# Second-layer bias of the edge network: from matmuls to ScalarE writes into PSUM, with tanh in two halves

## The chip, the cores and the metric

The kernel runs on one core of a Trainium2 chip. The metric is the device time of one execution in microseconds, as the median of several runs. The profile is one execution recorded by the hardware profiler; its span goes from the first to the last instruction.

## What is computed

Two graph layers over 3125 nodes of 256 features and 53125 edges. The change concerns the edge messages of the first layer:

```python
gate = sigmoid(silu(rbf @ W1 + b1) @ W2 + b2)   # rbf: 53125 x 64, gate: 53125 x 256
msg = gate * h[src]
aggr = segment_sum(msg, dst, num_segments=3125)
```

After it come a node update, a second layer with six steps of diffusion over the graph, and the output. They are untouched.

## The kernel before, in words

`prepare` loads the inputs, normalizes the nodes, counts the edges of each bucket of 125 nodes, and lays out the edge windows. A window is 128 edges (WIN) of one bucket; a turn is four windows (NW = 4), and there are 110 turns. `prepare` also loads the weights on ScalarE's DMA queue (lines 224 to 231): W1, W2, b1, and b2 into three rows of `b2r` (line 229). GpSimd clears the tile `b2p` (line 190).

`edge_messages` (lines 515 to 716) is one block in which each engine runs its own loop over the turns, as a software pipeline of depth 4: in step s an engine works on turn s (`back(0)`), s-1, s-2, s-3 and s-4. The helper `pipeline` (line 478) writes the first and last steps out and runs the rest in a loop with registers. `need` (line 472) is a wait that is left out where its value is zero. The order inside a step is the order of the code:

- SyncE (line 558): four loads of edge attributes per turn, once the transposes of two turns before are done.
- GpSimd (line 573): four indirect gathers of node rows `hg` per turn, into a ring of four turns (DEEP = 4). The first gather of a turn waits until the messages that used its buffer are done.
- TensorE: two transposes of the attributes (604); the sums of windows 0 and 1 of turn s-4, two products each (586, 588); the first layer of turn s-1, which multiplies two halves of 64 rows of the array (618); the second layer of turn s-2: first two bias products (628), one for each of the two PSUM banks of `psG`, which multiply a tile of ones with the bias in three bf16 parts and open the accumulation; then the products of windows 0 and 1 (594); the sums of windows 2 and 3 of turn s-4; the products of windows 2 and 3 (594). Each fp32 product is two instructions in the trace.
- ScalarE: copies the transposes to SBUF (647), makes the fp16 high half of the messages of turn s-3 (652), the two SiLUs of turn s-1 (658), and one tanh over all of `psG` of turn s-2 (664). The tanh waits for all the products of that turn, and TensorE's next bias products wait for the tanh (line 626).
- VectorE: adds the sums of turn s-4 into `t.sums` (685) in two pairs, with the low half of the messages of turn s-3 between (698); makes the one-hot mask of turn s-2 (705), waits for the gate and the gathered rows, and makes the messages (712). The sigmoid is written as (tanh(x/2) + 1) times half a row.

Before its loop VectorE splits the bias into three bf16 parts (`split_row`, line 673) and copies them into `b2p` (675).

The lines that set who may start when are these:

```python
need(pe, gate_ready, g.n)                                   # 626, before the bias products
start=True, stop=False)                                     # 629, the bias products open both banks
down(g, (2, 3)).then_inc(gate_done, 1)                      # 634
act.wait_ge(gate_done, g.n + 1)                             # 662
nc.scalar.activation(gate[:, :, :], psG[:, :, :], ACT.Tanh, scale=0.5).then_inc(gate_ready, 1)   # 664
dve.wait_ge(gate_ready, g.n + 1)                            # 708
```

Of the kernel before, what the change touches and what calls it, by code (L numbers as in the profile page):

```python
# [4 lines left out]
FP32 = mybir.dt.float32  # L5
FP16 = mybir.dt.float16
BF16 = mybir.dt.bfloat16
# [3 lines left out]
ACT = mybir.ActivationFunctionType  # L11
# [5 lines left out]
D = 256  # L17
# [10 lines left out]
NW = 4  # L28
# [76 lines left out]
def prepare(nc, t, x, src, dst, attr, in_order, h_dram, ids_dram, W1, b1, W2, b2):  # L105

    with ExitStack() as ctx:
        sb = lambda n, s, d: ctx.enter_context(nc.sbuf_tensor(n, s, d))
# [59 lines left out]
        @block.gpsimd  # L168
        def _(pool):

            pool.iota(t.cols_i[:, :], pattern=[[1, COLS]], base=0, channel_multiplier=0).then_inc(made, 1)
            pool.wait_ge(made, 1)
            pool.tensor_copy(t.cols_all[:, :], t.cols_i[:, :]).then_inc(made, 1)
            pool.tensor_copy(t.cols[:, :], t.cols_i[:, 0:128]).then_inc(made, 1)
            pool.memset(t.ident[:, :], 0.0).then_inc(made, 1)
            pool.memset(t.before[:, :], 1.0).then_inc(made, 1)
            pool.memset(t.ones[:, :], 1.0).then_inc(made, 1)
            pool.memset(t.ones_h[:, :], 1.0).then_inc(made, 1)
            pool.wait_ge(made, 7)
            pool.affine_select(out=t.ident[:, :], in_=t.ident[:, :], compare_op=ALU.not_equal, fill=1.0,  # L180
                               base=0, pattern=[[-1, 128]], channel_multiplier=1).then_inc(made, 1)

            pool.affine_select(out=t.before[:, :], in_=t.before[:, :], compare_op=ALU.is_gt, fill=0.0,
                               base=0, pattern=[[1, 128]], channel_multiplier=-1).then_inc(made, 1)
            pool.iota(t.place_i[:, :], pattern=[[0, 1]], base=0, channel_multiplier=1).then_inc(made, 1)
            pool.iota(start_i[:, :], pattern=[[IDW * GRP, IDC]], base=0, channel_multiplier=GRP).then_inc(made, 1)
            pool.wait_ge(made, 11)
            pool.tensor_copy(t.place[:, :], t.place_i[:, :]).then_inc(made, 1)
            pool.tensor_copy(start_f[:, :], start_i[:, :]).then_inc(made, 1)
            pool.memset(t.b2p[:, :, :], 0.0)  # L190
            pool.memset(t.sums[:, :, :], 0.0)
            pool.wait_ge(rows_at, 1)
            gather_ids(pool, t, raw, (src, dst), raw_in)
            pool.wait_ge(rows_ready, 1)
            pool.tensor_copy(t.group_row[:, :], row_f[:, 1, :])
            sort_gpsimd(pool)
# [25 lines left out]
        @block.scalar  # L222
        def _(act):
            for odd in range(2):
                act.dma_start(t.w1[odd * R:(odd + 1) * R, :], W1).then_inc(w_in, 16)
            act.dma_start(t.w2[:, :, :], W2.rearrange("(m p) n -> p m n", p=128)).then_inc(w_in, 16)
            act.dma_start(t.b1c[:, :], b1.rearrange("(m p) -> p m", p=128), allow_slow_non_contiguous=True).then_inc(w_in, 16)
            for r in range(3):
                act.dma_start(t.b2r[r:r + 1, :], b2.rearrange("(o n) -> o n", o=1)).then_inc(w_in, 16)
            for k, a in enumerate((src, dst)):  # L230
                act.dma_start(ids_dram[k:k + 1, :], a.rearrange("(o n) -> o n", o=1)).then_inc(ids_copied, 16)
            for c in range(CHUNKS):
                at = slice(c * XC, (c + 1) * XC)
                act.wait_ge(var_ready, c + 1)
                nc.scalar.activation(rstd[:, at], nmr[:, at], ACT.Sqrt).then_inc(std_ready, 1)
                act.wait_ge(norm_ready, c + 1)
                for n in range(c * XC, (c + 1) * XC):
                    last = nc.scalar.activation(hs[:, n, :], xs[:, n, :], ACT.Relu, bias=nmr[:, n:n + 1],
                                                scale=rstd[:, n:n + 1])
                last.then_inc(h_ready, 1)  # L240
                if c == 2:
                    act.wait_ge(rows_set, 1)
                    nc.scalar.copy(t.group_bucket[:, :], ps_row[:, 0, 0:NG]).then_inc(bucket_set, 1)
                    nc.scalar.copy(t.group_bucket_i[:, :], ps_row[:, 0, 0:NG])
            act.wait_ge(w_in, 7 * 16)

        @block.vector
        def _(dve):
# [223 lines left out]
def need(eng, sem, value):  # L472

    if not isinstance(value, int) or value > 0:
        eng.wait_ge(sem, value)
# [39 lines left out]
def edge_messages(nc, t, h_dram, attr, attr_in_order):  # L515

    with ExitStack() as ctx:
        sb = lambda n, s, d: ctx.enter_context(nc.sbuf_tensor(n, s, d))
        pb = lambda n, s: ctx.enter_context(nc.psum_tensor(n, s, FP32))
        sem = lambda n: ctx.enter_context(nc.semaphore(n))  # L520
        w1, w2, b1c, b2p = t.w1, t.w2, t.b1c, t.b2p
        b2w = sb("b2w", [3, 3, D], FP32)
        b2s = sb("b2s", [3, D], BF16)
        at = sb("attr_tile", [128, 2, NW, R], FP32)
        hg = sb("hg", [128, DEEP, NW, D], FP32)
        rT = sb("rT", [2 * R, 2, 2 * WIN], FP32)
# [1 line left out]
        gate = sb("gate", [128, NW, D], FP32)  # L528
# [5 lines left out]
        psH = pb("psH", [128, 2, 2, 2 * WIN])  # L534
        psG = pb("psG", [128, NW, D])
        psA = pb("psA", [128, BANKS, 512])
        names = ["chain", "b_split", "turned", "copied", "up_done", "hid_ready", "gate_done", "gate_ready",
                 "msg_ready", "high_ready", "low_ready", "hot_ready", "sum_done", "sum_added"]
        (chain, b_split, turned, copied, up_done, hid_ready, gate_done, gate_ready,
         msg_ready, high_ready, low_ready, hot_ready, sum_done, sum_added) = (sem("m_" + n) for n in names)  # L540
        rec_in = [sem("rec_in0"), sem("rec_in1")]
        hg_in = [sem(f"hg_in{q}") for q in range(DEEP)]
# [36 lines left out]
        def _(pe):  # L579
            bank_free = (0, 2 - NW, 3 - NW, 1)  # L580

            def add_up(g, windows):
                for j in windows:
                    bank = j % BANKS
                    need(pe, sum_added, g.n * NW + bank_free[j])
                    nc.tensor.matmul(psA[:, bank, 0:D + 1], hot[:, g.slot, j, :], msg_hi[:, g.slot, j, :],
                                     start=True, stop=False)
                    nc.tensor.matmul(psA[:, bank, 0:D], hot[:, g.slot, j, :], msg_lo[:, g.slot, j, :],
                                     start=False, stop=True).then_inc(sum_done, 1)

            def down(g, windows):
                for j in windows:
                    for m in range(2):
                        last = nc.tensor.matmul(psG[:, j, :], hid[:, g.slot, j % 2, m, j // 2 * WIN:(j // 2 + 1) * WIN], w2[:, m, :],  # L594
                                                start=False, stop=(j % 2 == 1 and m == 1))
                return last

            def step(back):
# [21 lines left out]
                    last.then_inc(up_done, 1)  # L620
                g = back(2)
                if g is not None:
                    if isinstance(g.n, int) and g.n == 0:
                        pe.wait_ge(b_split, 1)
                    pe.wait_ge(hid_ready, g.n + 1)
                    need(pe, gate_ready, g.n)
                    for half in range(2):
                        nc.tensor.matmul(psG[:, 2 * half:2 * half + 2, :].rearrange("p j d -> p (j d)"), t.ones_h[:, :],
                                         b2p[:, :, :].rearrange("p j d -> p (j d)"), start=True, stop=False)
                    down(g, (0, 1))  # L630
                if g4 is not None:
                    add_up(g4, (2, 3))
                if g is not None:
                    down(g, (2, 3)).then_inc(gate_done, 1)

            pipeline(pe, TURNS, DEPTH, step)
# [1 line left out]
        @block.scalar  # L638
        def _(act):
            act.preload_act_table(ACT.Silu)  # L640

            def step(back):
                g = back(0)
# [15 lines left out]
                    last.then_inc(hid_ready, 1)  # L659
                g = back(2)  # L660
                if g is not None:
                    act.wait_ge(gate_done, g.n + 1)
                    need(act, msg_ready, g.n)
                    nc.scalar.activation(gate[:, :, :], psG[:, :, :], ACT.Tanh, scale=0.5).then_inc(gate_ready, 1)  # L664

            pipeline(act, TURNS, DEPTH, step)

# [1 line left out]
        def _(dve):  # L669
            link = Link(dve, chain)  # L670
            v = nc.vector
            link(v.memset(msg_hi[:, :, :, D:D + 1], MSG_SCALE))
            split_row(nc, link, t, b2s, t.b2r, b2w)
            for j in range(2):
                v.tensor_copy(b2p[0:3, j, :], b2s[:, :]).then_inc(chain, 1)
            dve.wait_ge(chain, link.n + 2)
            dve.sem_inc(b_split, 1)

            def add(g, windows, buckets):
                for j in windows:  # L680
# [6 lines left out]
            def step(back):  # L687
# [15 lines left out]
                if g is not None:  # L703
# [1 line left out]
                    v.tensor_tensor(hot[:, g.slot, :, :], t.cols[:, 0:128].rearrange("p (o c) -> p o c", o=1).to_broadcast([128, NW, 128]),  # L705
                                    t.local_of[:, bass.ds(g.n * NW, NW)].rearrange("p (j o) -> p j o", o=1).to_broadcast([128, NW, 128]),
                                    ALU.is_equal).then_inc(hot_ready, 1)
                    dve.wait_ge(gate_ready, g.n + 1)
                    dve.wait_ge(hg_in[g.deep], (g.round + 1) * (16 * NW))
                    need(dve, high_ready, g.n)  # L710
                    need(dve, low_ready, g.n)
# [887 lines left out]
def gnn_kernel(nc, x, src, dst, attr, W1, b1, W2, b2, U1, c1, U2, c2, Win, bin_, Wout, bout, out):  # L1599
# [11 lines left out]
    t = Tables()  # L1611
    with ExitStack() as ctx:
# [19 lines left out]
        with ExitStack() as nodes:  # L1632
# [9 lines left out]
            t.w1 = sb("w1", [2 * R, D], FP32)  # L1642
            t.w2 = sb("w2", [128, 2, D], FP32)
            t.b1c = sb("b1c", [128, 2], FP32)
            t.b2r = sb("b2r", [3, D], FP32)
            t.b2p = sb("b2p", [128, 2, D], BF16)
            t.sums = sb("sums", [P, NT, D + 1], FP32)
            t.x1 = sb("x1", [P, NT, D], FP32)
            t.h = sb("h", [P, NT, D], FP32)
# [45 lines left out]
```

## Time and profile before

| | us |
|---|---|
| runs (3), median | 2169.12 |
| runs, lowest and highest | 2165.25, 2169.83 |
| profiled execution | 2166.05 |
| its span | 2164.4 |

A row of the timeline reads: start in us from the span's start, duration in us, engine, line of the kernel, operation, output from inputs with partitions x elements and type, count, and in brackets the idle time of the engine just before with what ended it. PE is TensorE's products and PEld its weight loads, DVE is VectorE, ACT ScalarE, POOL GpSimd, SPq SyncE's queue. "issue" is time in which an engine waited for nothing that the profile shows. Ends of products are modelled, and neighbouring products overlap in their records.

### The profile page before, as it was taken

To read this page: it belongs to the slowest core of one execution; us is meant where nothing else is said; L and a number is where in the kernel's file an instruction comes from. 1 tells how busy PE (TensorE), PEld (TensorE's weight loads), DVE (VectorE), ACT (ScalarE), POOL (GpSimd) and SP (SyncE) were. 2 spreads that over 40 slices of the span, in tenths; PEclk is the share of its full clock that TensorE was granted. 3 is DMA by queue.
4 is the path that set the end of the run, shared out by engine and by line. 5 is a ranking of instruction groups with operands and counts; after the bars stand their busy time and mean duration, and the time that the engine had idled before them with its cause. 6 is when DMAs were issued, how large, how long until landed. Compare 5 with 4: busy or idle time off the path is not lost. (4 is left out here: it accounts for less than half of the span.)

```text
span 2164.4 us, 47219 instructions
## 1 busy us (share of the span) xinstructions
PE 1896.6 (88%) x13486; PEld 1483.8 (69%) x13486; DVE 1162.7 (54%) x2993; ACT 819.9 (38%) x1783; POOL 700.5 (32%) x642
## 2 busy tenths in 40 slices
PE   2899999999999779635666689999999999999977
PEld 1677777777777567422222268888888888888864
DVE  7477777777777743429999943233222232332211
ACT  3455555555555423312233333333331333333201
POOL 4677777777777321346620000000000000000000
PEclk7899999999999889766789999999999999999988
DMA  6433433333333110321200010000011000000026
GB/s 166 106 108 104 108 106 107 106 106 108 107 106 106 45 17 2 79 56 48 71 24 0 0 31 1 2 1 1 2 31 49 13 1 2 1 1 2 10 51 154
DMA packets 170443, 115.90 MB, mean 54 GB/s; under 512 B 100908, under 2 KB 156150, under 8 KB 170318
## 3 DMA queue, kind: packets, MB, share of 16 engines
q1 hardware_dynamic: 142386, 51.98, 10.4%
q0 software_dynamic: 23936, 58.31, 9.6%
q10 hardware_dynamic: 4006, 4.03, 0.7%
q8 instruction: 78, 1.28, 0.2%
q14 instruction: 37, 0.30, 0.1%
HBM read 93.43 MB, written 21.23 MB: 53 GB/s over the span
## 5 line engine op out<-in xcount | busy, mean ns | idle before, releaser
L1286 PE MATMUL ps_term<-term,counts 125*128 125x256 f16 x7500 | 821.5, 273 | 11.9 <-DVEq L1318 11.9
L1286 PEld LDWEIGHTS ps_term<-term,counts 125*128 125x128 f16 x7500 | 734.4, 98 | 99.0 <-issue 11.8
L573 POOL DMA_INDIRECT hg<-h_nodes,src_of x440 | 524.5, 1192 | 161.8 <-issue 119.2
L594 PE MATMUL psG<-w,hid 128*128 128x256 f32 x1760 | 416.2, 379 | 0.0
L594 PEld LDWEIGHTS psG<-w,hid 128*128 128x128 f32 x1760 | 326.5, 190 | 51.7 <-issue 0.3
L1326 DVE SCALAR_TENSOR_TENSOR val<-ps_term,inv_deg,low_sum 125x128 f32<-125x128 f32 x300 | 105.2, 351 | 451.6 <-ACT low_sum L1298 430.3
L1091 PE MATMUL ps_count<-hot_key,hot_part 128*128 128x325 f16 x1000 | 188.3, 336 | 124.1 <-DVE hot_key L1155 123.4
L1091 PEld LDWEIGHTS ps_count<-hot_key,hot_part 128*128 128x128 f16 x1000 | 72.3, 106 | 240.0 <-DVE hot_key L1155 189.0
L1298 ACT ACTIVATE low_sum<-ps_term,inv_deg 125x128 f32<-125x128 f32 x300 | 110.1, 367 | 267.0 <-PE ps_term L1286 266.7
L685 DVE TENSOR_TENSOR sums<-sums,psA 125x257 f32 x440 | 184.4, 419 | 47.6 <-DVE sums L685 38.4
L712 DVE SCALAR_TENSOR_TENSOR msg<-gate,hg 128x1024 f32<-128x1024 f32 x110 | 136.0, 1237 | 121.5 <-ACT gate L664 121.5
L1105 ACT CAST counts<-ps_count 125x325 f32 (+1 forms) x250 | 94.3, 432 | 217.6 <-PE ps_count L1091 217.6
L664 ACT ACTIVATE gate<-psG 128x1024 f32<-128x1024 f32 x110 | 112.7, 1024 | 160.6 <-PE psG L594 160.6
L652 ACT ACTIVATE msg_hi<-msg 128x1024 f16<-128x1024 f32 x110 | 116.5, 1059 | 133.8 <-DVE msg L712 133.8
L1155 DVE TENSOR_SCALAR hot_key<-cols_h,key 128x625 f16<-128x625 f16 x500 | 164.3, 387 | 0.0
L698 DVE SCALAR_TENSOR_TENSOR msg_lo<-msg,msg_hi 128x1024 f16<-128x1024 f32 x110 | 134.9, 1226 | 25.7 <-ACT msg_hi L652 25.4
L1330 DVE TENSOR_TENSOR low_sum<-val,term 125x128 f32<-125x128 f32 x250 | 73.0, 292 | 134.1 <-ACT term L1303 134.1
L1303 ACT CAST term<-val 125x128 f32 (+1 forms) x250 | 74.4, 298 | 173.5 <-DVE val L1326 173.5
L658 ACT ACTIVATE hid<-psH,b1c 128x512 f32<-128x512 f32 x220 | 137.4, 675 | 3.3 <-PE psH L618 3.3
L1151 DVE TENSOR_SCALAR hot_part<-cols,part 128x128 f16<-128x128 f32 x500 | 134.8, 341 | 0.0
L1305 ACT ACTIVATE term<-low_sum 125x128 f32 (+1 forms) x250 | 77.3, 309 | 131.6 <-DVE low_sum L1330 131.6
L618 PE MATMUL psH<-rT,w 64*128 64x256 f32 x880 | 126.7, 407 | 0.0
(222 smaller groups left out, 1506.6 us busy)
## 6 DMA issues: line engine op xcount, KB each, us to landing
attr_tile<-in_edge_attr SPq DMA_DIRECT2D x440, 32.0 KB
hg<-h_nodes,src_of POOLq DMA_INDIRECT x440
x<-in_x SPq DMA_DIRECT2D x5, 560.0 KB
h_nodes<-h SPq DMA_DIRECT2D x5, 560.0 KB
x_nodes<-x SPq DMA_DIRECT2D x1, 2800.0 KB
y_nodes<-y ACTq DMA_DIRECT2D x5, 560.0 KB
ys<-y_nodes SPq DMA_DIRECT2D x10, 280.0 KB
y_scaled<-ys SPq DMA_DIRECT2D x10, 280.0 KB
```

The source lines that it names most:

```text
L573: pool.indirect_dma_start(out=hg[:, n % DEEP, j % NW, :], out_offset=None, in_=h_dram[:, :], in_offset=bass.IndirectOffsetOnAxis(ap=t.src_ ...
L594: last = nc.tensor.matmul(psG[:, j, :], hid[:, g.slot, j % 2, m, j // 2 * WIN:(j // 2 + 1) * WIN], w2[:, m, :], start=False, stop=(j % 2 = ...
L618: last = nc.tensor.matmul(psH[:, odd, m, :], w1[odd * R:(odd + 1) * R, m * 128:(m + 1) * 128], rT[odd * R:(odd + 1) * R, g.slot, :], start ...
L652: nc.scalar.mul(msg_hi[:, g.slot, :, 0:D], msg[:, :, :], MSG_SCALE / 2).then_inc(high_ready, 1)
L658: last = nc.scalar.activation(hid[:, g.slot, :, m, :], psH[:, :, m, :], ACT.Silu, bias=b1c[:, m:m + 1])
L685: v.tensor_tensor(at_b, at_b, psA[0:P, j % BANKS:j % BANKS + 1, 0:D + 1], ALU.add).then_inc(sum_added, 1)
L698: v.scalar_tensor_tensor(out=msg_lo[:, g.slot, :, :], in0=msg[:, :, :], scalar=MSG_SCALE / 2, in1=msg_hi[:, g.slot, :, 0:D], op0=ALU.mult, ...
L712: v.scalar_tensor_tensor(out=msg[:, :, :], in0=gate[:, :, :], scalar=1.0, in1=hg[:, g.deep, :, :], op0=ALU.add, op1=ALU.mult).then_inc(msg ...
L1091: last = nc.tensor.matmul(ps[g.slot][:, h, 0:(k1 - k0) * Q], hot_part[:, g.slot, j, :], hot_key[:, g.slot, j, k0 * Q:k1 * Q], start=(j == ...
L1151: last = v.tensor_scalar(hot_part[:, g.slot, j, :], t.cols[:, 0:128], part[:, bass.ds(g.n * PW + j, 1)], None, ALU.is_equal)
L1155: v.tensor_scalar(hot_key[:, g.slot, j, :], cols_h[:, :], key[:, bass.ds(g.n * PW + j, 1)], None, ALU.is_equal).then_inc(key_ready, 1)
L1286: last = nc.tensor.matmul(ps[m % SL][:, 0:2 * HALF], t.counts[0:P, n * N_NODES + k * P:n * N_NODES + k * P + 128], term[odd][:, k, :], sta ...
```

## The change

The bias is loaded once, broadcast to all 128 partitions. Four opening products (identity times W2) run once ahead of the loop, two in each bank of `psG`; they leave every column of both banks in the state in which a later product adds to what stands there. ScalarE then writes the bias into both banks, and again into each half as soon as it has read that half. All second-layer products add (`start=False`). The tanh is done in two halves of 512 columns, one per bank: the first waits for the products of windows 0 and 1 alone. After each half ScalarE waits for its own tanh and writes the bias for the next turn. TensorE waits for each half's bias before that half's products. VectorE waits for both halves of the gate.

```diff
@@ prepare
-            pool.memset(t.b2p[:, :, :], 0.0)
...
-            for r in range(3):
-                act.dma_start(t.b2r[r:r + 1, :], b2.rearrange("(o n) -> o n", o=1)).then_inc(w_in, 16)
+            act.dma_start(t.b2_all[:, :], b2.partition_broadcast(128)).then_inc(w_in, 16)
...
-            act.wait_ge(w_in, 7 * 16)
+            act.wait_ge(w_in, 5 * 16)
@@ edge_messages, TensorE
+            for j in range(NW):
+                last = nc.tensor.matmul(psG[:, j, :], t.ident[:, :], w2[:, 0, :], start=(j % 2 == 0), stop=(j % 2 == 1), skip_group_check=True)
+            last.then_inc(opened, 1)
+
...
-                                                start=False, stop=(j % 2 == 1 and m == 1))
+                                                start=False, stop=(j % 2 == 1 and m == 1), skip_group_check=True)
...
-                    if isinstance(g.n, int) and g.n == 0:
-                        pe.wait_ge(b_split, 1)
                     pe.wait_ge(hid_ready, g.n + 1)
-                    need(pe, gate_ready, g.n)
-                    for half in range(2):
-                        nc.tensor.matmul(psG[:, 2 * half:2 * half + 2, :].rearrange("p j d -> p (j d)"), t.ones_h[:, :],
-                                         b2p[:, :, :].rearrange("p j d -> p (j d)"), start=True, stop=False)
-                    down(g, (0, 1))
+                    pe.wait_ge(seeded, g.n * 2 + 1)
+                    down(g, (0, 1)).then_inc(half_done, 1)
                 if g4 is not None:
                     add_up(g4, (2, 3))
                 if g is not None:
+                    pe.wait_ge(seeded, g.n * 2 + 2)
                     down(g, (2, 3)).then_inc(gate_done, 1)
@@ edge_messages, ScalarE
+            def seed(a, b):
+                nc.scalar.copy(psG[:, a:b, :], t.b2_all[:, :].rearrange("p (o d) -> p o d", o=1).to_broadcast([128, b - a, D])
+                               ).then_inc(seeded, 1)
+
+            act.wait_ge(opened, 1)
+            seed(0, 2)
+            seed(2, 4)
...
-                    act.wait_ge(gate_done, g.n + 1)
                     need(act, msg_ready, g.n)
-                    nc.scalar.activation(gate[:, :, :], psG[:, :, :], ACT.Tanh, scale=0.5).then_inc(gate_ready, 1)
+                    for half, done in enumerate((half_done, gate_done)):
+                        at = slice(2 * half, 2 * half + 2)
+                        act.wait_ge(done, g.n + 1)
+                        nc.scalar.activation(gate[:, at, :], psG[:, at, :], ACT.Tanh, scale=0.5).then_inc(gate_ready, 1)
+                        act.wait_ge(gate_ready, g.n * 2 + half + 1)
+                        seed(2 * half, 2 * half + 2)
@@ edge_messages, VectorE
-            split_row(nc, link, t, b2s, t.b2r, b2w)
-            for j in range(2):
-                v.tensor_copy(b2p[0:3, j, :], b2s[:, :]).then_inc(chain, 1)
-            dve.wait_ge(chain, link.n + 2)
-            dve.sem_inc(b_split, 1)
...
-                    dve.wait_ge(gate_ready, g.n + 1)
+                    dve.wait_ge(gate_ready, g.n * 2 + 2)
```

## Rows read from the trace of the kernel before

**Rows 1.** Stretch of the edge messages: busy us (count) per engine, granted clock, DMA share

```profile
67.20:749.60 682.40, 676.53 (x3940) 526.20 (x3938) 503.60 (x768) 383.05 (x545) 508.58 (x425) 1.00 0.38 102
```

**Rows 2.** Waits, 300 to 500 us: total us, times, longest us

```profile
ACT gate L664 <- PE psG L594: 47.1, 33, 1.5
```

**Rows 3.** Lines 628 and 594: duration ns min/median/max, starts; idle us and times before 628

```profile
L628 PEld LDWEIGHTS psG<-b2p,ones_h x220: 95/97/118, 67.2 to 736.9; 128*128 128x128 bf16 x110
  issue: 37.4, 110
...
L594 PEld LDWEIGHTS psG<-w,hid x1760: 188/190/333, 67.6 to 740.8; 128*128 128x128 f32 x196
```

**Rows 4.** Timeline of one turn, TensorE's products

```profile
403.42 0.38 PE L604 MATMUL psT<-ident,attr_tile 128*128 128x128 f32 x2
...
404.17 1.13 PE L618 MATMUL psH<-rT,w 64*128 64x256 f32 x8
405.24 0.61 PE L628 MATMUL psG<-b2p,ones_h 128*128 128x512 bf16 x2
405.68 1.89 PE L594 MATMUL psG<-w,hid 128*128 128x256 f32 x8
...
409.58 0.38 PE L604 MATMUL psT<-ident,attr_tile 128*128 128x128 f32 x2
```

**Rows 5.** Timeline of the same turn, ScalarE

```profile
403.62 1.02 ACT L664 ACTIVATE gate<-psG 128x1024 f32<-128x1024 f32 x1 [1.54 <-PE psG L594]
404.54 0.37 ACT L647 COPY rT<-psT 128x256 f32<-128x256 f32 x1
406.25 1.06 ACT L652 ACTIVATE msg_hi<-msg 128x1024 f16<-128x1024 f32 x1 [1.34 <-DVE msg L712]
407.21 1.25 ACT L658 ACTIVATE hid<-psH,b1c 128x512 f32<-128x512 f32 x2
```

**Rows 6.** Timeline of the same turn, VectorE

```profile
404.88 1.26 DVE L712 SCALAR_TENSOR_TENSOR msg<-gate,hg 128x1024 f32<-128x1024 f32 x1 [1.13 <-ACT gate L664]
...
407.34 1.23 DVE L698 SCALAR_TENSOR_TENSOR msg_lo<-msg,msg_hi 128x1024 f16<-128x1024 f32 x1 [0.24 <-ACT msg_hi L652]
...
409.11 0.42 DVE L685 TENSOR_TENSOR sums<-sums,psA 125x257 f32 x1 [0.21 <-DVE sums L685]
409.45 0.68 DVE L705 TENSOR_TENSOR hot_dst<-cols,local_of 128x512 f16<-128x512 f32 x1
410.83 1.22 DVE L712 SCALAR_TENSOR_TENSOR msg<-gate,hg 128x1024 f32<-128x1024 f32 x1 [0.70 <-ACT gate L664]
```

**Rows 7.** Waits of SyncE's queue, 100 to 700 us: total us, times, longest us

```profile
SPq L557 <- PE psT L604: 117.3, 98, 1.5
```

**Rows 8.** Timeline, GpSimd's gathers, and VectorE's low half beside the first of them

```profile
400.87 0.95 POOL L573 DMA_INDIRECT hg<-h_nodes,src_of  x1 [0.30 <-issue]
400.96 1.23 DVE L698 SCALAR_TENSOR_TENSOR msg_lo<-msg,msg_hi 128x1024 f16<-128x1024 f32 x1 [0.19 <-ACT msg_hi L652]
...
406.41 0.94 POOL L573 DMA_INDIRECT hg<-h_nodes,src_of  x1 [0.58 <-DVE msg L712]
407.66 1.74 POOL L573 DMA_INDIRECT hg<-h_nodes,src_of  x1 [0.30 <-issue]
409.70 1.26 POOL L573 DMA_INDIRECT hg<-h_nodes,src_of  x1 [0.30 <-issue]
411.26 1.62 POOL L573 DMA_INDIRECT hg<-h_nodes,src_of  x1 [0.30 <-issue]
```

**Rows 9.** Timeline and groups before the loop: idle times that cover the edits there

```profile
19.41 0.21 ACT L235 ACTIVATE rstd<-nmr 125x5 f32<-125x5 f32 x1 [11.59 <-DVE nmr L262]
...
L80 POOL DMA_INDIRECT ids_raw<-in_src,row_at x4 | 4.5, 1116 | 15.0 <-DVE row_at L296 14.1 <-issue 0.9
...
55.64 0.69 PE L604 MATMUL psT<-ident,attr_tile 128*128 128x128 f32 x2 [12.26 <-DMA attr_tile<-in_edge_attr]
...
73.22 1.23 DVE L712 SCALAR_TENSOR_TENSOR msg<-gate,hg 128x1024 f32<-128x1024 f32 x1 [21.79 <-ACT gate L664]
```

More of the change, by code:

```diff
@@ L520, in edge_messages @@
         sem = lambda n: ctx.enter_context(nc.semaphore(n))
-        w1, w2, b1c, b2p = t.w1, t.w2, t.b1c, t.b2p
-        b2w = sb("b2w", [3, 3, D], FP32)
-        b2s = sb("b2s", [3, D], BF16)
+        w1, w2, b1c = t.w1, t.w2, t.b1c
         at = sb("attr_tile", [128, 2, NW, R], FP32)
@@ L536, in edge_messages @@
         psA = pb("psA", [128, BANKS, 512])
-        names = ["chain", "b_split", "turned", "copied", "up_done", "hid_ready", "gate_done", "gate_ready",
+        names = ["chain", "opened", "turned", "copied", "up_done", "hid_ready", "half_done", "gate_done", "seeded", "gate_ready",
                  "msg_ready", "high_ready", "low_ready", "hot_ready", "sum_done", "sum_added"]
-        (chain, b_split, turned, copied, up_done, hid_ready, gate_done, gate_ready,
+        (chain, opened, turned, copied, up_done, hid_ready, half_done, gate_done, seeded, gate_ready,
          msg_ready, high_ready, low_ready, hot_ready, sum_done, sum_added) = (sem("m_" + n) for n in names)
@@ L1644, in gnn_kernel @@
             t.b1c = sb("b1c", [128, 2], FP32)
-            t.b2r = sb("b2r", [3, D], FP32)
-            t.b2p = sb("b2p", [128, 2, D], BF16)
+            t.b2_all = sb("b2_all", [128, D], FP32)
             t.sums = sb("sums", [P, NT, D + 1], FP32)
```

## Prediction

> **What bounds the kernel now.** The change touches one stage, the edge messages, which runs from 67 us to 750 us of the span in 110 turns of four 128-edge windows. The view of stretches gives TensorE 676.53 us of these 682.40 at full granted clock, ScalarE 383.05 [rows 1]. Busy products overlap in this profile, so I look for who waits. In a 200 us stretch of 33 turns the longest wait is that of ScalarE's gate for TensorE, 47.1 us [rows 2], and no line of that view has TensorE waiting for another engine. The view of the bias line agrees: over the whole stage its weight loads stood 37.4 us, in 110 gaps, behind "issue", which is no wait for anybody [rows 3]. So a turn lasts as long as TensorE needs. The timeline shows one: transposes at 403.42, the next at 409.58. The stage's steady turns are 6.155 us: the 109 steps from the first bias load at 67.2 to the last at 736.9 average 6.14, slower start and shorter end included [rows 3, 4].
>
> **What the change removes.** In that turn the two bias products start at 405.24 and the first product of the second layer at 405.68: 0.44 us [rows 4]. They go. Two things may stay. Ahead of each bias load the loader idles 0.34 us (37.4 in 110), after the eight first-layer products, which use half the rows of the array each [rows 3, 4]; the second layer's first load will stand behind the same gap. That load is 0.190 us where the bias load is 0.097 [rows 3], so 0.09 of the gain is lost if it isn't hidden, and nothing if it is. No row is nearer to either end: between 0.35 and 0.44 I take the middle, 0.395 us per turn, a turn of 5.76.
>
> The gap of 0.34 could also be the wait for the gate (its tanh ended at 404.64 [rows 5], long before 405.24), which the change replaces by an equally old wait. The page "TensorEngine Tiling (Array Packing)" of the Trainium skill, section "Tiling Modes", says that a change of tiling mode drains TensorE; by it the gap stays and the gain is 0.35 to 0.44, while without it some 0.2 more could go. No run here shows which.
>
> **What it adds to ScalarE.** Today a turn holds a copy (0.37), the high half of the messages (1.06), two SiLUs (1.25) and a tanh over 1024 columns (1.02) [rows 5]. From 0.37 at 256 columns and 1.02 at 1024 a column costs 0.85 ns, so half a tanh is 1.02 - 0.43 = 0.59. The bias copy of 512 columns from SBUF I take from the 1024-column operation with an SBUF input: 1.06 - 0.43 = 0.63; the upper bound is that whole row, 1.06, the lower one 0.58 by the copy from PSUM. Each turn now has two of each: 0.37 + 1.06 + 1.25 + 2 x 0.59 + 2 x 0.63 = 5.12 busy, and each bias copy waits for the tanh before it on the same engine. A wait on the engine's own last result costs VectorE 0.21 [rows 6]; I take that, between 0.03 (high half's end 407.31 to the low half at 407.34) and 0.24 (gate's end 404.64 to the messages at 404.88) [rows 5, 6]. Sum 5.5 of 5.76 us.
>
> Busy time alone doesn't decide; the ring of ScalarE and VectorE does. Messages 1.23, 0.11 to the high half, 1.06, SiLUs 1.25, half tanh 0.59, own wait 0.21, bias copy 0.63, half tanh 0.59, 0.03 to the next messages, less three overlaps of 0.10 that ScalarE shows between neighbours (407.21 against 407.31) [rows 5, 6]: 5.40, or 5.5 with the 0.21 more that a message start like that at 404.88 shows, in every second turn. That is 0.25 under TensorE's turn. Queued behind the last bias copy are the copy out of the transposes and the high half, for which VectorE's low half waits: 0.21 + 0.63 + 0.27 after the tanh, while the messages take 1.23 + 0.11, so the high half starts no later. The second-half bias has a turn of time before TensorE wants it. The first tanh can start when the first four windows' products are done, some 2.2 us before the last; so after the last product only 0.59 instead of 1.02 us stand ahead of the messages.
>
> **Other engines.** VectorE's own row from messages to mask, 404.88 to 410.13, is 5.25 us [rows 6]: fits. SyncE waits for the transposes 1.2 us per turn (117.3 in 98) [rows 7]: it has room for 0.4. GpSimd is the close one: two turns cost it eight gathers with pauses and only one extra wait for messages, 0.58 where other pauses are 0.30 [rows 8]; it has 0.14 us per turn to spare, less than 0.4. But a gather is slow only when it starts under a two-input VectorE operation: it then ends 0.83 after that operation's end (low half ends 408.57, gather 409.40; mask 410.13, gather 410.96; messages 412.05, gather 412.88), and otherwise takes 0.95 [rows 6, 8]. With zero at the end of the messages, low half at 1.20 to 2.43, mask 3.31 to 3.99 and the next messages 4.53 to 5.76: gathers run 1.13 to 2.08, 2.38 to 3.33 (under the very end of the low half), 3.63 caught by the mask to 4.82, 5.12 caught by the messages to 6.59, and the next starts at 6.89, which is 1.13 in the next turn. Four per turn at 5.76 without an added wait: the catches shift with VectorE.
>
> **Edits at nothing.** Three small bias loads become one broadcast on ScalarE's queue, which then idles 11.59 us for VectorE; GpSimd's cleared memset stands before 14.1 us of waiting; the split of the bias on VectorE stands before 21.79 us of idle time; the opening products and the first two bias copies stand before the first transposes, for which TensorE waited 12.26 us for edge attributes and ScalarE with it [rows 9]. Without that cover they'd cost at most some 5 us, once.
>
> **Sum.** 110 turns x 0.395 = 43.5, and 0.4 once for the shorter last tanh: 44 us. The profiled execution took 2166.05 (span 2164.4), so 2122. It stands 3.1 below the median of the runs, 2169.12, and inside their range; I say 2123, with 2113 (0.44 and 3 for ends) to 2131 (0.35) as this case's own range.
>
> **Rivals.** (1) ScalarE's ring takes over. If a bias copy costs 1.06, the ring is 5.83 to 5.93, the gain 0.22 to 0.32 per turn, the time 2131 to 2143. For it: only 0.25 us of room. Against: no row has 512 columns near 1.06.
>
> (2) The gap goes with the bias: 0.44 + 0.21 per turn, some 2097, if the GpSimd pattern still fits.
>
> (3) VectorE waits for gathers. In the new pattern messages want to start 0.5 us after the mask, while the gather caught by the mask runs to 0.83 after it; if VectorE had to wait for its end, a turn would be 4.82 + 1.23 = 6.05 and the time about 2156. Against it: the messages at 410.83 began under a gather that ran to 410.96, and the low half at 400.96 began 0.09 after a gather and both ran at full speed [rows 6, 8]. The page "SBUF — State Buffer" of the Trainium skill, section "Who interferes with whom", says that whichever of two such operations starts first holds the shared port pair for its whole instruction; by that rule this rival would be the outcome. The trace shows both running together, so it gets little.
>
> (4) Slower: the gather that now starts 0.09 us before the low half (400.87 against 400.96 [rows 8]) comes later than it and is caught. Then only three gathers fit into a turn, the lead of four turns runs out, and the messages wait for gathers: four gathers are 4 x (0.95 + 0.30) = 5.0 plus catches of up to 0.79 + 0.31 + 0.67 = 1.77, so a turn of up to 6.77, and up to 2233 us. It decides once the catches exceed 1.15 per turn; today they average 1.0 (6.155 less 0.14 less 5.0). Against it: the low half hangs on the same 0.11 + 1.06 after the messages as today.
>
> If the accumulate state that the opening products leave did not hold, the bias would be wrong and the time the same: that changes no number.
>
> **Chances.** Forecast 0.60; ring 0.14; gap gone 0.06; VectorE waiting for gathers 0.05; these are faster by over 0.2% (4.3 us, about what a measurement of this kernel can tell from no change): 0.85. Several of these together eating the gain to within 4.3 us: 0.07. Slower by GpSimd: 0.08. The range holds the forecast and the ring: 2110 to 2147.
>
> **What would show it.** Right: no bias products; transposes 5.7 to 5.8 us apart; the loader's gap of about 0.33 now ahead of the second layer; ScalarE busy about 5.1 per turn, half tanhs 0.59, bias copies 0.63; two gathers in four caught each turn. Wrong: weight loads waiting for the bias copies (ring), a long idle between gate and messages with a GpSimd gather ending in it (port), or messages waiting for gather data (slower).

## The result, and the profile after

| | before | after |
|---|---|---|
| median of the runs (4 each), us | 2167.86 | 2132.46 |
| lowest and highest | 2165.25, 2169.83 | 2128.79, 2133.78 |
| ratio | 1 | 0.9835, 95% interval 0.9818 to 0.9852 |
| profiled execution, us | 2166.05 | 2132.76 |

The change is faster by 35.4 us, 1.65%. The forecast was 2123 in a range of 2110 to 2147: right in sign and mechanism, 9 us too hopeful, and just outside the likeliest case's own 2113 to 2131. By the time alone the rival in which ScalarE's ring takes over, put at 2131 to 2143, would fit better; only the rows and the experiments below tell the two apart. (A ring is a chain of waits that closes on itself once per turn; the slowest ring sets the turn.)

The granted clock of TensorE over this stage is 1.00, the 2.4 GHz level, in the profile before, in the one after and in those of all the experiments, so the clock explains none of the differences. Where the time went is read from the starts of the second layer's weight loads. The view of that line after the change, with duration ns min/median/max, then first and last start:

```profile
L594 PEld LDWEIGHTS psG<-w,hid x1760: 186/190/337, 68.6 to 703.4; 128*128 128x128 f32 x196
```

Before, the bias load opened this work at 67.2 and its last load stood at 740.8 [rows 3]: 673.6 us. Now it is 634.8, so the stage is 38.8 us shorter. The profiled executions differ by 33.3 only: the stage starts 1.4 later, and from the last load to the end there are 1427.8 us where there were 1423.6. Those 4.2 come behind the edge messages, in stages that the change doesn't touch. The diffusion's products, for one, before (first line) and after (second line), in the views of their lines:

```profile
L1286 PE MATMUL ps_term<-term,counts x7500: 272/273/421, 1261.9 to 2093.6; 125*128 125x256 f16 x198
```

```profile
L1289 PE MATMUL ps_term<-term,counts x7500: 272/273/421, 1225.6 to 2060.2; 125*128 125x256 f16 x198
```

They take 831.7 and 834.6 us. Over the profiled executions of the experiments below they take between 831.5 and 835.0, in no order with the turns: 835.0 stands both in a kernel with the turn of before and in one with a shorter turn. So this looks like spread from one execution to the next and not like a cost of the change.

One turn of the timeline after the change, TensorE's products and its weight loads (done by what is called the loader here):

```profile
304.26 0.38 PE L604 MATMUL psT<-ident,attr_tile 128*128 128x128 f32 x2
...
305.01 1.13 PE L618 MATMUL psH<-rT,w 64*128 64x256 f32 x8
...
306.07 1.59 PEld L594 LDWEIGHTS psG<-w,hid 128*128 128x128 f32 x8 [0.33 <-ACT psG L639]
306.08 1.99 PE L594 MATMUL psG<-w,hid 128*128 128x256 f32 x8
...
307.91 0.27 PE L586 MATMUL psA<-msg_hi,hot_dst 128*128 128x257 f16 x1
...
310.07 0.38 PE L604 MATMUL psT<-ident,attr_tile 128*128 128x128 f32 x2
```

Transposes are 5.81 us apart (5.815 over many turns) against 6.155 [rows 4]. From the first layer to what follows it is 1.07 us as before (305.01 to 306.08; 404.17 to 405.24 before). But the eight products of the second layer's first half, 1.89 us in all before [rows 4], now take 1.99. The 0.44 of the bias products is gone and 0.10 has come back at the head of these products, where the second layer's load of 0.19 now stands behind the loader's gap. Before, a bias load of 0.10 stood there. The net gain is 0.34 per turn, 37 us in 109 turns.

ScalarE in the same turn:

```profile
302.72 0.59 ACT L670 ACTIVATE gate<-psG 128x512 f32<-128x512 f32 x1
303.35 0.59 ACT L639 COPY psG<-b_all 128x512 f32<-128x512 f32 x1
304.46 0.60 ACT L670 ACTIVATE gate<-psG 128x512 f32<-128x512 f32 x1 [0.52 <-PE psG L594]
305.09 0.59 ACT L639 COPY psG<-b_all 128x512 f32<-128x512 f32 x1
```

The first half's bias copy ends at 303.94, over 2 us before the load at 306.07, and that copy is the only one that this load waits for. So the 0.33 is the old gap, and the name in the brackets is no more than the latest work that the load had to wait for: in the run below without any bias copy the same gap stands, put down to "issue". A releaser whose work ended long before the wait is not the cause.

Waits after the change, 300 to 500 us (total us, times, longest):

```profile
POOL hg L569 <- issue: 42.0, 138, 0.3
DVE msg L715 <- ACT gate L670: 20.4, 35, 0.8
...
ACT gate L670 <- PE psG L594: 14.3, 34, 0.5
```

ScalarE now waits 14.3 us for TensorE where it waited 47.1 [rows 2]: it is nearer to being a bound. GpSimd waits for nobody; its 138 pauses of 0.3 stand under "issue".

### The profile page after: what moved, and what is told of

Read it like the earlier page. It is cut to its first block and busy times, and to the rows that moved or that the text cites. A ratio compares the mean times of both kernels' runs of the same rounds, so it can differ in the third digit from the quotient of the medians.

```text
span 2131.2 us, 47498 instructions
## 1 busy us (share of the span) xinstructions
PE 1862.4 (87%) x13274; PEld 1464.9 (69%) x13274; DVE 1157.6 (54%) x2981; ACT 961.7 (45%) x2115; POOL 683.7 (32%) x641
## 5 line engine op out<-in xcount | busy, mean ns | idle before, releaser
L1289 PE MATMUL ps_term<-term,counts 125*128 125x256 f16 x7500 | 824.8, 274 | 11.6 <-DVEq L1321 11.6
L569 POOL DMA_INDIRECT hg<-h_nodes,src_of x440 | 502.3, 1142 | 146.1 <-issue 133.5
L594 PE MATMUL psG<-w,hid 128*128 128x256 f32 x1760 | 427.5, 386 | 0.0
L594 PEld LDWEIGHTS psG<-w,hid 128*128 128x128 f32 x1760 | 317.3, 190 | 72.0 <-ACT psG L639 34.1
L1158 DVE TENSOR_SCALAR hot_key<-cols_h,key 128x625 f16<-128x625 f16 x500 | 159.7, 377 | 0.0
L670 ACT ACTIVATE gate<-psG 128x512 f32<-128x512 f32 x220 | 131.2, 596 | 47.6 <-PE psG L594 47.6
L639 ACT COPY psG<-b_all 128x512 f32<-128x512 f32 x222 | 130.9, 590 | 9.5 <-PE psG L579 2.5
```

The lines of the kernel that those rows point to most:

```text
L569: pool.indirect_dma_start(out=hg[:, n % DEEP, j % NW, :], out_offset=None, in_=h_dram[:, :], in_offset=bass.IndirectOffsetOnAxis(ap=t.src_ ...
L639: nc.scalar.copy(psG[:, a:b, :], t.b2_all[:, :].rearrange("p (o d) -> p o d", o=1).to_broadcast([128, b - a, D])).then_inc(seeded, 1)
L670: nc.scalar.activation(gate[:, at, :], psG[:, at, :], ACT.Tanh, scale=0.5).then_inc(gate_ready, 1)
L1158: v.tensor_scalar(hot_key[:, g.slot, j, :], cols_h[:, :], key[:, bass.ds(g.n * PW + j, 1)], None, ALU.is_equal).then_inc(key_ready, 1)
L1289: last = nc.tensor.matmul(ps[m % SL][:, 0:2 * HALF], t.counts[0:P, n * N_NODES + k * P:n * N_NODES + k * P + 128], term[odd][:, k, :], sta ...
```

## The experiments

Each was timed beside the kernel before, on the same chip; the ratios are to that kernel. "Turn" is the distance of transposes in the timeline.

### The bias products left out, nothing in their place

```diff
-                                                start=False, stop=(j % 2 == 1 and m == 1))
+                                                start=(j % 2 == 0 and m == 0), stop=(j % 2 == 1 and m == 1), skip_group_check=True)
...
-                    for half in range(2):
-                        nc.tensor.matmul(psG[:, 2 * half:2 * half + 2, :]..., t.ones_h[:, :], b2p..., start=True, stop=False)
```

> The kernel before with the bias products left out and nothing in their place (the bias is not added; the first second-layer product of each bank opens the accumulation). Theory: TensorE's turn alone sets the time and ScalarE's added copies are hidden, so this takes the same turn as the changed kernel, 5.81 to 5.82 us, and the same time, 2128 to 2136. Rival: ScalarE's copies and half tanhs cost part of the gain; then this kernel is faster than the changed one by more than 4 us, with a turn under 5.78.

Measured: 2134.14, ratio 0.9847 (0.9831 to 0.9863). The time is as the theory has it, the turn only half: it alternates. Transposes, and a wait of TensorE's loader:

```profile
305.55 0.38 PE L604 MATMUL psT<-ident,attr_tile 128*128 128x128 f32 x2
311.36 0.38 PE L604 MATMUL psT<-ident,attr_tile 128*128 128x128 f32 x2
311.68 0.10 PEld L586 LDWEIGHTS psA<-msg_hi,hot_dst 128*128 128x128 f16 x1 [0.18 <-DVE sums L682]
317.29 0.38 PE L604 MATMUL psT<-ident,attr_tile 128*128 128x128 f32 x2
```

5.81 and 5.93 in turn: in every second turn TensorE waits for VectorE's sums to free a PSUM bank. The kernel still has the whole tanh, so the messages and with them the sums come later. Nearly all of the gain is the products' removal; the last 0.06 us per turn needs something else, which the next runs look for.

### The changed kernel with one tanh over both banks

```diff
+                    act.wait_ge(gate_done, g.n + 1)
                     need(act, msg_ready, g.n)
-                    for half, done in enumerate((half_done, gate_done)):
-                        at = slice(2 * half, 2 * half + 2)
-                        act.wait_ge(done, g.n + 1)
-                        nc.scalar.activation(gate[:, at, :], psG[:, at, :], ACT.Tanh, scale=0.5).then_inc(gate_ready, 1)
-                        act.wait_ge(gate_ready, g.n * 2 + half + 1)
-                        seed(2 * half, 2 * half + 2)
+                    nc.scalar.activation(gate[:, :, :], psG[:, :, :], ACT.Tanh, scale=0.5).then_inc(gate_ready, 1)
+                    act.wait_ge(gate_ready, g.n + 1)
+                    seed(0, 2)
+                    seed(2, 4)
...
-                    dve.wait_ge(gate_ready, g.n * 2 + 2)
+                    dve.wait_ge(gate_ready, g.n + 1)
```

> The changed kernel with one tanh over both banks and both bias copies behind it. Theory: the halves are not needed for the gain; the messages come 0.43 us later in the turn, which VectorE's idle time takes: turn 5.81 to 5.82, time 2128 to 2137. Rival: the halves keep VectorE and the gathers in time; then the turn is over 5.85 and the time over 2140, with TensorE waiting for VectorE's sums or the messages for gathers.

Measured: 2140.54, ratio 0.9876 (0.986 to 0.9893), 8 us above the changed kernel; the turn is 5.90. I expected no difference; the rival's side is right, though not by its mechanism. ScalarE, the load that waits, and the second half's products at either end of the turn:

```profile
300.25 1.89 PE L594 MATMUL psG<-w,hid 128*128 128x256 f32 x8
...
302.18 1.02 ACT L668 ACTIVATE gate<-psG 128x1024 f32<-128x1024 f32 x1 [1.08 <-PE psG L594]
...
303.24 1.11 ACT L639 COPY psG<-b_all 128x512 f32<-128x512 f32 x2
...
303.88 1.59 PEld L594 LDWEIGHTS psG<-w,hid 128*128 128x128 f32 x8 [0.38 <-ACT psG L639]
...
306.15 1.89 PE L594 MATMUL psG<-w,hid 128*128 128x256 f32 x8
```

Here the releaser is real: the first of the two copies ends at 303.24 + 0.59 = 303.83, the load starts 0.05 later, and the gap is 0.38 (0.41 a turn later) where it was 0.33. With the whole tanh the first bias copy stands between one turn's last product and the next turn's first: it is in TensorE's own ring. It closes: from the last product's end at 302.14, 0.04 to the tanh, 1.02, 0.04, 0.59 and 0.05 to the load, and 4.16 from there to the next turn's last product at 308.04 make the 5.90. The halves take the copy out of it.

### The kernel before with the tanh in two halves

```diff
-                    need(pe, gate_ready, g.n)
+                    need(pe, gate_ready, g.n * 2)
...
-                    down(g, (0, 1))
+                    down(g, (0, 1)).then_inc(half_done, 1)
...
-                    act.wait_ge(gate_done, g.n + 1)
                     need(act, msg_ready, g.n)
-                    nc.scalar.activation(gate[:, :, :], psG[:, :, :], ACT.Tanh, scale=0.5).then_inc(gate_ready, 1)
+                    for half, done in enumerate((half_done, gate_done)):
+                        at = slice(2 * half, 2 * half + 2)
+                        act.wait_ge(done, g.n + 1)
+                        nc.scalar.activation(gate[:, at, :], psG[:, at, :], ACT.Tanh, scale=0.5).then_inc(gate_ready, 1)
...
-                    dve.wait_ge(gate_ready, g.n + 1)
+                    dve.wait_ge(gate_ready, g.n * 2 + 2)
```

> The kernel before with the tanh in two halves alone; bias products stay. Theory: TensorE's turn stays 6.155, so the time is that of before, 2163 to 2171, and the messages start 0.4 us earlier. Rival: the earlier messages shift the catches of GpSimd's gathers or shorten the turn; then the time moves by more than 5 us.

Measured: 2166.01, ratio 0.9993 (0.9984 to 1.0003): nothing, with a turn of 6.155. By themselves the halves are worth nothing, since in the kernel before TensorE waited neither for the gate nor for the sums.

### No bias products, tanh in two halves

This is the edit of the last run on top of the first; what it computes lacks the bias.

> The kernel before without bias products (the bias is not added) and with the tanh in two halves: the changed kernel without ScalarE's copies. Theory (the halves bring VectorE's sums in time, and the copies cost nothing): every turn is 5.81 to 5.82, without the alternating 5.93 of the run with the whole tanh and without waits of TensorE for sums; time 2128 to 2135, the same as the changed kernel. Rival (the copies delay something): this kernel is faster than the changed one by more than 4 us, 2127 or less; or the alternation stays and so does 2134.

Measured: 2129.63 (2127.74 to 2130.16), ratio 0.9821 (0.9804 to 0.9837), which overlaps the changed kernel's 0.9818 to 0.9852. The turn is 5.815 in every turn, and TensorE's waits for sums are gone:

```profile
100.44 0.38 PE L604 MATMUL psT<-ident,attr_tile 128*128 128x128 f32 x2
106.26 0.38 PE L604 MATMUL psT<-ident,attr_tile 128*128 128x128 f32 x2
112.07 0.38 PE L604 MATMUL psT<-ident,attr_tile 128*128 128x128 f32 x2
...
PEld psG L594 <- issue: 11.6, 35, 0.3
```

So ScalarE's copies and their waits cost nothing in the turn (5.815 with them and without), and the gap ahead of the second layer, 11.6 us in 35, is there without them. The 2.8 us between the medians are not in the turns: from the last load to the end this profile has 1425.0 us where the changed kernel's has 1427.8.

### The first layer ahead of the sums

```diff
                     last.then_inc(turned, 1)
-                g4 = back(4)
-                if g4 is not None:
-                    pe.wait_ge(high_ready, g4.n + 1)
-                    pe.wait_ge(low_ready, g4.n + 1)
-                    add_up(g4, (0, 1))
                 g = back(1)
...
                     last.then_inc(up_done, 1)
+                g4 = back(4)
+                if g4 is not None:
+                    pe.wait_ge(high_ready, g4.n + 1)
+                    pe.wait_ge(low_ready, g4.n + 1)
+                    add_up(g4, (0, 1))
                 g = back(2)
```

> The changed kernel with TensorE's first layer ahead of the sums of windows 0 and 1, so that behind the half-array products stand 16-bit products with a weight load of 0.10 us and not the second layer's of 0.19. Theory (the gap belongs to the change from half the array to all of it): the loader's 0.33 us gap moves ahead of the sums, none is left ahead of the second layer, and the turn is 5.70 to 5.74: 2118 to 2126. Rival (the gap belongs to the waits ahead of the second layer, or VectorE's sums come too late): the gap stays there, the turn is 5.80 or longer, 2130 to 2145.

Measured: 2121.53 (2119.42 to 2123.09), ratio 0.9787 (0.9771 to 0.9804), below the changed kernel's interval: the fastest version of this study, with nothing left out. The turn is 5.725:

```profile
300.29 0.38 PE L604 MATMUL psT<-ident,attr_tile 128*128 128x128 f32 x2
...
300.60 1.14 PE L613 MATMUL psH<-rT,w 64*128 64x256 f32 x8
...
301.66 0.10 PEld L586 LDWEIGHTS psA<-msg_hi,hot_dst 128*128 128x128 f16 x1 [0.33 <-issue]
...
302.12 1.89 PE L594 MATMUL psG<-w,hid 128*128 128x256 f32 x8
...
306.01 0.38 PE L604 MATMUL psT<-ident,attr_tile 128*128 128x128 f32 x2
```

The 0.33 gap has moved with the first layer, away from the second layer and its waits; the second layer's eight products are back at 1.89. What stands behind the gap is now a load of 0.10.

The same swap in the kernel before, where the load behind the gap is 0.10 either way:

> The kernel before with the first layer ahead of the sums of windows 0 and 1, as in the faster version. Theory (what the swap gains is the second layer's 0.19 us load, exposed since the bias load of 0.10 no longer stands ahead of it): here the 16-bit load behind the gap is 0.10 either way, so the turn stays 6.14 to 6.17 and the time 2162 to 2172. Rival (the swap gains by itself, from the order or the clock): the turn falls to about 6.06, as it did from 5.815 to 5.725, and the time is about 2157 or less.

Measured: 2167.04, ratio 0.9996 (0.9986 to 1.0005), with a turn of 6.155:

```profile
305.07 0.38 PE L604 MATMUL psT<-ident,attr_tile 128*128 128x128 f32 x2
...
306.45 0.10 PEld L586 LDWEIGHTS psA<-msg_hi,hot_dst 128*128 128x128 f16 x1 [0.33 <-issue]
...
306.90 0.59 PE L628 MATMUL psG<-b2p,ones_h 128*128 128x512 bf16 x2
...
311.23 0.38 PE L604 MATMUL psT<-ident,attr_tile 128*128 128x128 f32 x2
```

The gap has moved here too, and nothing is gained: the bias products take 0.59 away from the gap and 0.61 behind it [rows 4], so a 16-bit load behind the gap costs 0.02 at most. The swap gains nothing by itself. It gains the 0.09 to 0.10 that the removal of the bias products had exposed.

### Each bias copy twice

```diff
             def seed(a, b, base):
                 nc.scalar.copy(psG[:, a:b, :], t.b2_all...).then_inc(seeded, 1)
+                act.wait_ge(seeded, base + 1)
+                nc.scalar.copy(psG[:, a:b, :], t.b2_all...).then_inc(seeded, 1)
```

TensorE's waits on `seeded` count four copies per turn instead of two.

> The changed kernel with each bias copy done twice, the second waiting for the first. Theory (TensorE sets the turn, ScalarE's ring has 0.3 to 0.6 us of room): one more copy costs 0.63 in the ring between the tanh halves and uses that room up; with all its work back to back ScalarE takes 5.88, so the turn is 5.85 to 5.97 and the time 2136 to 2150, with hardly any idle time left on ScalarE. Rival (ScalarE already sets the turn at 5.815): two more copies lengthen every turn by 1.1 to 1.3 us, and the time is 2250 to 2275.

Measured: 2149.01, ratio 0.9908 (0.9891 to 0.9926). The turn alternates between 6.04 and 5.91, on average 5.98: a little over the theory's 5.97, and far from the 6.9 or more of the rival. The stretch 300 to 500 us (busy us and count of PE, PEld, DVE, ACT, POOL, then granted clock, DMA share and GB/s), and a wait:

```profile
300.00:500.00 200.00, 199.00 (x1138) 152.30 (x1138) 152.83 (x234) 195.22 (x336) 159.49 (x134) 1.00 0.41 110
```

```profile
PEld psA L586 <- DVE sums L691: 7.5, 33, 0.3
```

ScalarE is busy 195.22 of 200 us, and TensorE waits for the sums that follow late messages. Added work of some 1.26 us per turn, two copies of 0.59 with their waits of 0.04, lengthened it by 0.17: the rest went into ScalarE's idle time. So ScalarE isn't what sets the changed kernel's turn, and this is what its being the bound looks like.

### The low half's products left out

```diff
                     nc.tensor.matmul(psA[:, bank, 0:D + 1], hot[:, g.slot, j, :], msg_hi[:, g.slot, j, :],
-                                     start=True, stop=False)
-                    nc.tensor.matmul(psA[:, bank, 0:D], hot[:, g.slot, j, :], msg_lo[:, g.slot, j, :],
-                                     start=False, stop=True).then_inc(sum_done, 1)
+                                     start=True, stop=True).then_inc(sum_done, 1)
```

> The changed kernel without the four products of the low half of the messages per turn (the sums then lack the low half). TensorE's turn would be 5.815 - 0.43 = 5.39. Theory: the ring of ScalarE and VectorE is 5.2 to 5.4 and the gathers follow VectorE down to about 5.3, so the turn is 5.38 to 5.47 and the time 2083 to 2095. Rival (gathers or VectorE are nearly the bound already): the turn stays over 5.6, the time over 2108, with messages waiting after the gate or for gathers, and TensorE waiting for the sums.

Measured: 2090.86, ratio 0.9649 (0.9633 to 0.9666). The turn alternates between 5.38 and 5.50, 5.44 on average. In every second turn (18 of 37) TensorE waits 0.2 us for VectorE's sums, as it did in the first run: once TensorE's own turn is down to 5.38, the messages and what follows them begin to hold TensorE up. The gathers follow. Waits, 300 to 500 us:

```profile
POOL hg L569 <- issue: 45.1, 148, 0.3
...
PEld psA L586 <- DVE sums L686: 3.4, 18, 0.2
```

Four gathers per turn (148 in 37), none waiting for messages. GpSimd is no bound down to this turn.

## Why the prediction was right, and where its size was off

**The bound: right.** TensorE set the turn before and sets it after. Removing its products shortened the turn; taking ScalarE's copies away again changed nothing (5.815 with them and without).

**What the removal gives: the term that was mis-sized.** "Between 0.35 and 0.44 I take the middle, 0.395 us per turn": it measured 0.34 (6.155 to 5.815), just below the lower end. The gap stayed, as predicted, and what the second layer's load takes over a bias load was wholly exposed: 0.10 per turn, where the middle had put 0.045. Taking the middle was a choice that no row supported; the swap and its control decide it now. With 0.34 the sum would have been 37.8 and the forecast about 2129. The remaining 3 us or so lie outside the turns, where the changed kernel's profile starts the stage 1.4 later and takes 4.2 longer behind it.

**The gap: settled.** The rival in which it vanishes with the wait for the gate is out: it stands behind the half-array products wherever they are put, before the second layer or before the sums, with copies or without. (The 0.21 more per turn that this rival was given has no row beside it.) "TensorEngine Tiling (Array Packing)" of the Trainium skill, section "Tiling Modes", says that changing the tiling mode drains TensorE; the trace agrees, with 0.33 us on the loader at each change from half the array to all of it, and 0.21 (0.17 in the swapped version) at each change the other way. That a drain is what happens there is the page's word; the runs show the place and the time.

**ScalarE: right, with two sizes too high.** Half tanhs 0.60 (0.59 predicted), bias copies 0.59 (0.63), the wait for the own tanh 0.04 (302.72 + 0.59 = 303.31 to 303.35) and not 0.21. Busy work per turn: 0.37 + 1.06 + 1.25 + 2 x 0.60 + 2 x 0.59 = 5.06 against 5.12. The ring of ScalarE and VectorE was put at 5.4, and 5.5 in every second turn; with the measured sizes the same sum gives 5.2 and 5.4. It doesn't contain the sums, and these are what TensorE first waits for in the run without the low products. ("The first four windows' products" in the prediction should read windows 0 and 1, half of a turn's four; the 2.2 us are right.)

**What the halves are for: missed in part.** I let the shorter second tanh count 0.4 us once, and named the early start of the first half as room. In fact the two halves are needed for the whole gain: with one tanh the first bias copy enters TensorE's ring and 8 of the 35 us are lost (2140.5), and even without copies VectorE's sums come late (turn 5.87 on average against 5.815). In the kernel before they are worth nothing (2166.0), because TensorE waited for neither.

**GpSimd: right to the row.** The predicted pattern was two free gathers, one caught by the mask and one by the messages. Caught means that the gather starts under a VectorE operation with two inputs and ends some 0.8 us after that operation. One turn after the change:

```profile
307.64 0.94 POOL L569 DMA_INDIRECT hg<-h_nodes,src_of  x1 [0.30 <-issue]
307.72 1.23 DVE L701 SCALAR_TENSOR_TENSOR msg_lo<-msg,msg_hi 128x1024 f16<-128x1024 f32 x1 [0.23 <-ACT msg_hi L656]
308.89 0.95 POOL L569 DMA_INDIRECT hg<-h_nodes,src_of  x1 [0.30 <-issue]
309.83 0.69 DVE L708 TENSOR_TENSOR hot_dst<-cols,local_of 128x512 f16<-128x512 f32 x1
310.14 1.20 POOL L569 DMA_INDIRECT hg<-h_nodes,src_of  x1 [0.30 <-issue]
310.90 1.23 DVE L715 SCALAR_TENSOR_TENSOR msg<-gate,hg 128x1024 f32<-128x1024 f32 x1 [0.39 <-ACT gate L670]
311.64 1.31 POOL L569 DMA_INDIRECT hg<-h_nodes,src_of  x1 [0.30 <-issue]
```

The first gather starts 0.08 us before the low half and isn't caught. The slower rival, in which it is, did not come; nothing was run that forces it. The third gather, caught by the mask to 310.52, ran to 311.34, and the messages began at 310.90 in the middle of it. So VectorE doesn't wait for a gather under way, and the rival that cost it that wait (a turn of 6.05) is out. The page "SBUF — State Buffer" of the Trainium skill, section "Who interferes with whom", calls the shared port pair an exclusive lock, and beside VectorE's two-port modes it says that whoever issues first has the pair for the whole instruction. Read so for a gather and a two-input operation, as the prediction read it, it doesn't agree with these rows: the messages took their usual 1.23 from 310.90, with 0.44 of the gather to go. In what part of its record a gather uses the pair isn't shown.

**Edits at nothing: no cost that shows.** The first transposes came at 57.17 instead of 55.64 in the profiled execution, but at 55.63 in the swapped version, which has the same loads. Over the profiles of the five kernels with the new loads they come at 55.26 to 57.21, over the five with the old at 55.64 to 56.42, so a small cost, once, is neither shown nor excluded.

## What to carry to other kernels

Before removing an instruction from a bound engine, ask what stood hidden behind it: here a weight load of 0.19 us that came to the head of a group after a gap cost 0.10 us per turn, and a group with a load of 0.10 put there took it back. Work moved to an idle engine must also be kept out of the bound engine's ring: here the copies were free only because half the tanh, and so half the copies, could go ahead while TensorE still worked. A reordering that gives nothing in one version can give 11 us in the next, so retry the order after the bound has changed.

## What the hardware showed that was not expected

A ScalarE wait on its own last result cost 0.04 us, where the same kind of wait on VectorE stands at 0.21 [rows 6]. A ScalarE copy that writes 512 columns of PSUM, from 256 columns in SBUF read twice, took 0.59 us, like a tanh of 512 columns from PSUM to SBUF (0.60). Bias values written by ScalarE into a PSUM bank were added to by later products for 110 turns, after one round of opening products.
